# Dense groups, x gathers and message scatters moved between the stages of a two-layer graph network

**Trace summary.** The page is one execution under the profiler, slowest core; times in us unless marked ns, Lnnn a source line. Parts: engine busy times, 40 slices in busy tenths (PEclk is TensorE's granted clock), DMA queues, the critical chain, the costliest instruction groups (busy, mean ns, idle before and its releaser), DMA issues.

```text
span 1490.6 us, 24949 instructions
## 1 busy us (share of the span) xinstructions
PE 1100.7 (74%) x6919; PEld 866.0 (58%) x6919; DVE 1027.0 (69%) x4303; ACT 796.3 (53%) x1834; POOL 1017.4 (68%) x819
## 2 busy tenths in 40 slices
PE   0500399999994788898986377666668587899997
PEld 0300377777773676676776256555556465577775
DVE  1220199999982566676675498777878287899997
ACT  0300167666673465665664144444434176788997
POOL 6777587877877678778777668777787555445401
PEclk9965699999997899999998698888888799999999
DMA  6999777777767687878878534344342488999996
GB/s 271 413 416 418 291 155 158 153 153 155 152 144 126 174 215 185 212 198 212 213 186 179 116 101 103 99 109 105 101 105 70 113 214 229 267 301 302 307 291 201
DMA packets 216253, 295.09 MB, mean 198 GB/s; under 512 B 24678, under 2 KB 140948, under 8 KB 212532
## 3 DMA queue, kind: packets, MB, share of 16 engines
q1 hardware_dynamic: 155924, 234.03, 47.0%
q0 software_dynamic: 60192, 59.46, 24.5%
HBM read 136.46 MB, written 156.94 MB: 197 GB/s over the span
## 4 chain that ended last, share of the span: by engine, by line
POOL 34%; issue 19%; DMA 16%; PE 14%; DVE 9%; SPq 7%; ACT 1%; POOLq 0%; ACTq 0%; DVEq 0%
POOL sums_a_a L563 13%; POOL sums_a L572 7%; SPq L349 6%; POOL x_dst L547 5%; POOL table_y L616 4%; PE bY L1200 4%; DMA sums_a_a<-U,to_a 4%; POOL a_dst L539 4%; DMA sums_a<-x_src,dst_i 4%; PE bU L1222 4%; DMA xt<-in_x 3%; POOL x_src L531 2%; DVE st L855 2%; DMA x_dst<-sums_a_a,src_i 2%; PE bH L1186 2%
## 5 line engine op out<-in xcount | busy, mean ns | idle before, releaser
L563 POOL DMA_INDIRECT sums_a_a<-U,to_a x198 | 328.3, 1658 | 104.5 <-issue 52.1
L659 ACT ACTIVATE yd<-yd,nm,rs 128x128 f32<-128x128 f32 (+1 forms) x684 | 281.8, 481 | 0.0
L572 POOL DMA_INDIRECT sums_a<-x_src,dst_i x99 | 159.1, 1607 | 131.2 <-DMA sums_a<-x_src,dst_i 108.7
L1200 PE MATMUL bY<-wos,x1T 128*128 128x128 f32 (+1 forms) x782 | 156.7, 283 | 17.2 <-DVE yd L846 17.2
L855 DVE BATCH_NORM_STATS2 st<-yd 128x6 f32<-128x128 f32 (+1 forms) x782 | 167.9, 277 | 0.1
L1222 PEld LDWEIGHTS bU<-V,S 128*128 128x128 f32 x1188 | 145.1, 199 | 25.8 <-ACT V L710 20.6
L1200 PEld LDWEIGHTS bY<-wos,x1T 128*128 128x128 f32 (+1 forms) x782 | 127.8, 199 | 52.4 <-issue 52.4
L1222 PE MATMUL bU<-V,S 128*128 128x128 f32 x1188 | 151.0, 283 | 9.3 <-ACT V L710 8.4
L1200 PE MATMUL bY<-wos,x2T 128*128 128x128 f32 (+1 forms) x782 | 156.0, 282 | 0.0
L547 POOL DMA_INDIRECT x_dst<-sums_a_a,src_i x99 | 120.8, 1221 | 31.9 <-issue 27.7
L846 DVE TENSOR_TENSOR yd<-bY,xt 128x512 f32<-128x512 f32 x147 | 100.4, 683 | 52.9 <-PE bY L1200 44.0
(11 more groups left out here) (124 smaller groups left out, 2571.0 us busy)
## 6 DMA issues: line engine op xcount, KB each, us to landing
sums_a_a<-x_src SPq DMA_DIRECT2D x28, 1848.0 KB, 51.2
xt<-in_x SPq DMA_DIRECT2D x97, 256.0 KB, 2.9
table_y<-yd SPq DMA_DIRECT2D x97, 256.0 KB, 2.4
xt<-table_y SPq DMA_DIRECT2D x97, 256.0 KB, 4.1
x_dst<-sums_a SPq DMA_DIRECT2D x97, 256.0 KB, 4.0
out<-yd SPq DMA_DIRECT2D x97, 256.0 KB, 3.9
sums_a<-zeros SPq DMA_DIRECT2D x29, 768.0 KB, 6.3
rb<-src_as_float SPq DMA_DIRECT2D x66, 192.0 KB, 4.3
```

The source lines that it names most:

```text
L563: pool.indirect_dma_start(out=C_units, out_offset=rows_of(index, W * s.k + c), in_=UU[s.slot][:, c, :], in_offset=None, compute_op=ALU.add ...
L572: pool.indirect_dma_start(out=A2, out_offset=rows_of(to_a2, W * s.k + c), in_=x_src[:, W * s.k + c, :], in_offset=None, compute_op=ALU.add ...
L659: ins = nc.scalar.activation(y[0:p, q, :], y[0:p, q, :], ACT.Identity, scale=rs[g.slot][0:p, q:q + 1], bias=nm[g.slot][0:p, q:q + 1])
L1200: ins = mm(bY[0:p, q * D:(q + 1) * D], t[:, q * p:(q + 1) * p], wo_sb[:, h, :], start=(h == 0), stop=(h == 1))
```

**Starting point.**

| what | value |
|---|---|
| time, median of 3 runs | 1491.34 us (1488.11 to 1499.3) |
| profiled execution | 1492.37 us, span 1490.6 us |
| TensorE (PE) busy | 1100.7 us, 74% of the span |
| VectorE (DVE) busy | 1027.0 us, 69% |
| GpSimd (POOL) busy | 1017.4 us, 68% |
| ScalarE (ACT) busy | 796.3 us, 53% |
| chain that ended last | GpSimd 34%, issue 19%, DMA 16%, PE 14%, DVE 9% |

**Task.**

```python
def _agg_mean(feat, row, col, inv_deg, n):          # row, col: edges and one self loop per node
    return jax.ops.segment_sum(feat[col], row, num_segments=n) * inv_deg[:, None]

# layer 0
x1 = relu(_agg_mean(x, row, col, inv_deg, n) @ W1 + b1)
x2 = relu(_agg_mean(x1, row, col, inv_deg, n) @ W2 + b2)
x = layernorm(x + concatenate([x1, x2], -1) @ Wout + bout)
# layer 1
msg = relu(x[src] + edge_attr)
h = (1.0 + eps) * x + segment_sum(msg, dst, num_segments=n)
x = layernorm(x + relu(h @ V1 + c1) @ V2 + c2)
```

**Modification.** Dense groups: 46 instead of 50 in the first edge stage, six instead of two between the stages, 47 instead of 46 in the second, where the first two steps have none. The source-row gathers of the last four edge groups leave the first stage's loop; two groups' go behind the first a0 gathers, two behind the first gathers of the third stage. Of the eight message scatters inside the third stage most come at later steps. GpSimd scales two tiles, not one, and does so from group 76 instead of 84. SyncE issues each load of x and each store of `Y` one dense step later.

```diff
-    PRE, MID, DRAIN = 4, 2, 4
-    DENSE0 = 50
+    PRE, MID, DRAIN = 4, 6, 5
+    DENSE0 = 46
+    SKIP1 = 2
     DENSE1 = ND + DRAIN - PRE - DENSE0 - MID
     EARLY_SRC = 8
-    EARLY_A2 = 8
-    HELPED = 84
+    A2_AT = (8, 13, 18, 22, 26, 29, 30, 31)
+    SRC_LATER = 4
+    HELPED = 76
...
-            first, count = ((PRE, DENSE0), (PRE + DENSE0 + MID, DENSE1))[ph]
-            at = [first + (k + n) * count // G for n in range(2)] if k < G else [0, 0]
-            return [dense(d) for d in range(*at)]
+            first, count, skip = ((PRE, DENSE0, 0), (PRE + DENSE0 + MID, DENSE1, SKIP1))[ph]
+            if not skip <= k < G:
+                return []
+            return [dense(d) for d in range(*(first + (k - skip + n) * count // (G - skip) for n in range(2)))]
...
-                if not g.is_any(0):
-                    lagging(next_x, g, 1 - LD, ND)
-                lagging(store_y, g, 4, ND)
+                if not g.is_any(0, 1):
+                    lagging(next_x, g, 2 - LD, ND)
+                lagging(store_y, g, 5, ND)
...
-            rest = [(k, c) for k in range(EARLY_SRC, G) for c in range(W)]
+            rest = [(k, c) for k in range(EARLY_SRC, G - SRC_LATER) for c in range(W)]
...
                 gather_a0(edge(k))
+            for k in range(G - SRC_LATER, G - SRC_LATER // 2):
+                for c in range(W):
+                    gather_x_src(edge(k), c)
...
                 gather_sums(edge(k))
+            for k in range(G - SRC_LATER // 2, G):
+                for c in range(W):
+                    gather_x_src(edge(k), c)
...
-                if k and k % (G // EARLY_A2) == 0:
-                    add_messages(edge(k // (G // EARLY_A2) - 1))
-            for k in range((G - 1) // (G // EARLY_A2), G):
+                if k in A2_AT:
+                    add_messages(edge(A2_AT.index(k)))
+            for k in range(len(A2_AT), G):
                 add_messages(edge(k))
...
-                nc.gpsimd.tensor_scalar(yd[g.slot][0:p, j - 1, :], yd[g.slot][0:p, j - 1, :], rs[g.slot][0:p, j - 1:j],
-                                        nm[g.slot][0:p, j - 1:j], ALU.mult, ALU.add).then_inc(oNp, 1)
+                for q in range(j - 2, j):
+                    ins = nc.gpsimd.tensor_scalar(yd[g.slot][0:p, q, :], yd[g.slot][0:p, q, :], rs[g.slot][0:p, q:q + 1],
+                                                  nm[g.slot][0:p, q:q + 1], ALU.mult, ALU.add)
+                ins.then_inc(oNp, 1)
...
-                lagging(lambda b: scale(b, oNm, oN, 1), g, 3, NG)
+                lagging(lambda b: scale(b, oNm, oN, 1 if b.k < HELPED else 2), g, 3, NG)
```

**Effect.** Faster: a run takes 0.5% less time than it did.

The changed kernel took 1489.57 us (median of 12 runs, 1485.44 to 1492.53) beside 1498.91 us for the kernel before (12 runs, 1488.11 to 1504.54). Measured once more, the changed kernel had the ratio 0.991 (0.9868 to 0.9951). The kernel before spreads more: eight of its 12 runs took 1496.75 to 1504.54 us, and only the other four (1488.11 to 1491.59) fall where all 12 of the changed kernel lie.

What follows compares the result with a forecast made beforehand. GpSimd's single queue of indirect gathers and scatters was taken to set the end until about 840 us and again to 1170, TensorE close behind. 15+4-2-2+6+3 = 24 us gave 1467 us, range 1451 to 1486.

Steps and rivals of the forecast that it cites:

- First stage, 15 us forecast: First edge stage: twelve x_src gathers leave the scatter loop, 16 us of GpSimd's path; counted as 15 us gained.
- four dense groups fewer let TensorE follow: First edge stage: TensorE, nearly as full as GpSimd, loses four dense groups and so can follow; no size of its own.
- Boundary, 4 us forecast: First a0 gather to first a1 scatter: without dense work some 10 us suffice, six gathers add 8 us; 4 us gained.
- a hole of TensorE between the stages: Between the first two edge stages: TensorE busy only 23 of 50 us, so four more dense groups fit in.
- Second stage, 2 us of loss forecast: Second edge stage: about 9% more dense work per step, TensorE has slack, GpSimd still sets the pace; 2 us lost.
- strongest way to the other side: Second stage bound by TensorE, 31 steps about 1 us longer each; with no first-stage gain, 1500 us.
- Third stage, 2 us of loss and 6 of gain forecast: Third stage: six gathers at its start mostly fill a wait, 2 us lost; message scatters fill the tail's idle time, 6 gained.
- Last stage, 3 us forecast: Last stage: ScalarE and VectorE give up scaled tiles in at most 22 groups, transfers nearly full; 3 us gained.

**Why the prediction had the direction right and the size wrong.**

**The main cause.** About half a per cent was gained, 1489.57 us beside 1498.91, and not 1.6%, because moving instructions inside GpSimd's serial queue returned much less than their length. Twelve gathers of source rows of x (x_src), 16 us with their gaps, left the first edge stage, and that stage became 8.2 us shorter: by two profiles of each kernel it took 307.4 us before and 299.2 after. The other stages together returned nothing: from there to the end it took 910.8 us before and 913.8 after. That the first stage's gain rests on the gathers is shown by ten profiles of eight kernels: with all gathers in the first stage it took 306.7 to 308.1 us (three profiles, one of them with the four dense groups fewer), without the twelve 296.6 to 301.1 (seven).

**The step that failed.** The prediction added up 24 us, counting moved work at close to its own length and filled waits in full: 15 us for the first stage, 4 for the boundary between the first two edge stages, 2 lost in the second, 2 lost and 6 gained in the third, 3 gained in the last. By the two profiles of each kernel these five stages came to gains of 8.2, -1.0, -2.5, 2.3 and -1.9 us, some 5 us in all; by the medians of the timed runs the whole change is worth 9.3 us. So the first stage's term was about twice too large, and the boundary's and the last stage's gains did not come. The sum also stood on a median of three runs, 1491.34 us, 7.6 us below the median of 12.

**How the rest went.** From the first scatter of the first stage to the ninth message scatter, the first one behind the third stage, GpSimd waited for other engines' products 23.7 and 27.4 us before (ScalarE's copies at the start of the second stage, VectorE's rows in the third), and 6.4 and 6.9 us after: some 19 us of such waits were filled, mostly by the twelve gathers at their new places (with the gathers moved alone these waits were 6.1 us, with the rest of the change but not the gathers 17.1). But the queue's waits for landed scatters rose from 35.0 and 40.8 us to 45.8 and 48.1, about 9 us, and its gathers and scatters themselves took longer, 770.4 and 776.6 us before, 782.9 and 779.3 after, though they are the same ones. The whole stretch took 1003.3 and 1017.1 us before and 1003.4 and 1003.1 after. About half of the longer waits for landings lies in the first stage, where gathers left from between scatters: a scatter waits for the one before it to land, and with less in between more of that wait shows. The rest lies in the second stage, where the two profiles of the kernel before differ by more than that (20.5 and 28.2 us; after 28.0 and 29.1).

**First stage, 15 us forecast.** Twelve gathers of 1.04 us and their gaps, 16 us, were taken as gained almost in full. In the first pair of profiles gathers and gaps did shrink by 15.1 us, but the waits for landings grew from 14.5 to 17.8 us, and the 99 scatters took 2.3 us longer. The stage was 10.1 us shorter in that pair, 8.2 on average. The claim that four dense groups fewer let TensorE follow had no price: with them put back the first stage took 300.9 us, and with the dense groups in their new places but the gathers back 307.7.

**Boundary, 4 us forecast.** The forecast took some 10 us as enough from the third gather of the first stage's sums a0 (488.65 us) to the first scatter of the second stage into a1 (508.52 us), and added 8 us for six gathers; that leaves 2 us of gain, not 4. And 10 us could not be enough, as GpSimd's timeline of the kernel before shows (start, us, then the idle time before it and what ended it):

```profile
500.24 0.94 POOL L539 DMA_INDIRECT a_dst<-sums_a_a,unit_i  x1 [0.30 <-issue]
508.52 1.69 POOL L563 DMA_INDIRECT sums_a_a<-U,to_a  x1 [7.34 <-ACT U L720]
```

The a0 gathers themselves fill GpSimd from 488.65 to 501.18 us, 12.5 us. What stood idle behind them was 7.3 us, and six gathers take 8. The boundary grew from 22.2 to 23.3 us; without the six gathers it was 19.6. The row that was read as a hole of TensorE between the stages, 23 of 50 us from 440 us on, lies almost wholly ahead of the first a0 gather at 486.15 us, and so still in the first stage; TensorE was busy 27.7 us of it after the change.

**Second stage, 2 us of loss forecast.** It took 328.2 and 339.1 us before, 334.7 and 337.6 after: no difference that stands out of the spread. The strongest way to the other side, steps bound by TensorE, did not come: in the chain that ended last between 486 and 836 us TensorE has 11% and 17% before, nothing and 11% after. By the prediction's own terms that way adds up to some 1511 us, not 1500.

**Third stage, 2 us of loss and 6 of gain forecast.** The stage was 2.3 us shorter on average (344.6 and 349.3 us before, 347.7 and 341.6 after), which does not stand out of the spread. The parts point the way that was forecast, but rest on single profiles and are not shown: 341.1 us without the six gathers at its start, 345.2 on average (341.6 to 347.7) in five kernels with gathers and messages both moved, 350.6 and 347.9 with the gathers moved and the messages in their old places. What was missed is the other end: all eight message scatters, and not seven, now stand ahead of the last overwrite of `Y`. With the messages put back that overwrite came at about 1171 us instead of 1177, and the last stage, whose first load waits for it, took 307.5 us on average with the old places and 310.9 with the new.

**Last stage, 3 us forecast.** GpSimd's second tile and the earlier start of its help brought nothing that the time shows: with the old scales the kernel took 1489.28 us. A stretch of 77 groups took 218.5 us with the old scales put back, 216.2 and 217.7 in the changed kernel, and 218.9 and 217.3 in the kernel before.

**What stays open.** The moved gathers alone measured 1499.53 us where the whole change took 1493.94 and the kernel before 1504.79. Which of the other parts brings the second half is not settled: each of them put back by itself left a ratio between 0.9918 and 0.9951, and the kernel before measured against itself had 0.9965 (0.9939 to 0.9991), so the differences between them say nothing. The stage lengths, from two profiles of each kernel, show about half of the 9.3 us between the medians; where the rest lies is open too.

**What to carry to other kernels.**

When one engine issues a serial queue of transfers, list its waits by releaser and count a moved instruction as gain only against a wait that it fills at its new place; an instruction that merely stands elsewhere in the queue costs the same there. Where each transfer waits for the one before it to land, work between two of them is partly free already, so taking it out returns less than its length (here 10.1 of 15.1 us in one pair of profiles, 8.2 us on average over two). And profile the unchanged kernel twice before pricing a stage: the second stage of the kernel before differed by 10.9 us between two executions.

**What the runs showed of the hardware.**

A gather on GpSimd can take more than twice its time while VectorE works. The changed kernel, GpSimd's timeline:

```profile
953.09 2.43 POOL L550 DMA_INDIRECT x_dst<-sums_a_a,src_i  x1 [0.30 <-issue]
955.83 0.96 POOL L550 DMA_INDIRECT x_dst<-sums_a_a,src_i  x1 [0.30 <-issue]
```

VectorE's timeline of the same kernel at that time:

```profile
953.16 0.56 DVE L1096 TENSOR_TENSOR a_dst<-x_src,bor 128x384 f32<-128x384 f32 x1
953.63 0.55 DVE L1091 TENSOR_TENSOR x_dst<-x_dst,c2r 128x384 f32<-128x384 f32 x1
954.10 0.55 DVE L1086 TENSOR_TENSOR pre<-x_dst 128x384 f32<-128x384 f32 x1
954.57 1.12 DVE L933 TENSOR_SCALAR S<-rb,raw 128x384 f32<-128x384 f32 x3
```

Two gathers of the same size take 2.43 and 0.96 us. The long one starts just before VectorE's three adds of 384 columns and ends at 955.52 us, within the last of the three comparisons that follow (they end at 955.69). By the short one's length it would have been over at 954.05 us, before the comparisons start, so by this timing the adds take part in holding it. In this profile 23 of the 99 gathers of this kind took over 1.5 us. Each of them meets such comparisons, and wherever it starts, it ends 0.17 to 0.19 us before the last of them does (22 gathers) or 0.12 us after (one). The 99 took 120.8 us in the first profile of the kernel before, 126.2 and 121.6 in the two of the changed kernel, and 119.2 to 126.3 in all ten. The Trainium skill, page "SBUF — State Buffer", section "SBUF: two separate sides", says that VectorE and GpSimd share a pair of ports as "an **exclusive lock**, not a bandwidth split", and that a VectorE instruction takes it in a two-port mode, or with two SBUF inputs against a GpSimd instruction that reads SBUF. The trace agrees as far as the gather's 1.47 us longer time under those instructions goes; no run here took the VectorE work away to prove it.
